# Cross-attention and quantised feed-forward on one core: merge's transposes one tile further back, the first weights and context scaled in one crossing, attention's first transfers released singly

**Trace summary.** The page is one execution under the profiler, slowest core; times in us unless marked ns, Lnnn a source line. Parts: engine busy times, 40 slices in busy tenths (PEclk is TensorE's granted clock), DMA queues, the critical chain, the costliest instruction groups (busy, mean ns, idle before and its releaser), DMA issues. The chain is left out here.

```text
span 3525.3 us, 54775 instructions
## 1 busy us (share of the span) xinstructions
PE 3405.6 (97%) x19242; PEld 1378.8 (39%) x19242; DVE 2489.1 (71%) x4059; ACT 2129.8 (60%) x2518; POOL 1637.1 (46%) x799
## 2 busy tenths in 40 slices
PE   6999998999999999999999999988989999899999
PEld 3444443333333333333333333324434444344444
DVE  6777776777777777777777777736664444577775
ACT  3444442577777777777776777665555555566655
POOL 0000000687887887888878878777631111100000
PEclk9999998899999999999999999999999999999999
DMA  5454444232322323323223233118854544565553
GB/s 200 155 174 166 173 161 131 69 89 67 92 75 81 90 63 89 89 67 91 78 78 91 66 90 91 51 56 296 308 206 179 195 190 183 233 273 239 217 214 119
DMA packets 216195, 491.35 MB, mean 139 GB/s; under 512 B 46210, under 2 KB 79618, under 8 KB 189194
## 3 DMA queue, kind: packets, MB, share of 16 engines
q1 hardware_dynamic: 202944, 438.51, 37.1%
q10 hardware_dynamic: 13056, 50.33, 3.8%
HBM read 251.77 MB, written 186.67 MB: 124 GB/s over the span
## 5 line engine op out<-in xcount | busy, mean ns | idle before, releaser
L927 DVE TENSOR_REDUCE p_half_max<-p_scores 128x1 f32<-128x512 f32 x2048 | 1286.6, 684 | 364.1 <-PE p_scores L1053 349.1
L894 POOL TENSOR_TENSOR p_pair_sum<-p_probT 128x1024 f32<-128x1024 f32 x512 | 1205.5, 2363 | 341.0 <-ACT p_probT L1020 340.8
L1020 ACT ACTIVATE p_probT<-p_scoresT 128x1024 f32<-128x1024 f32 x1024 | 1007.4, 1023 | 321.5 <-PE p_scoresT L1075 215.4
L1053 PE MATMUL p_scores<-p_kq 96*128 96x512 f16 x2048 | 700.2, 387 | 10.2 <-DMA p_kq<-p_hi_lo 10.0
L1072 PE MATMUL p_scoresT<-p_kq 106*128 106x512 f16 x2048 | 641.5, 380 | 6.5 <-ACT p_probT L1020 6.4
L1081 PE MATMUL p_acc<-p_probT,p_v 128*32 128x512 f32 x4112 | 506.7, 599 | 0.0
L1053 PEld LDWEIGHTS p_scores<-p_kq 96*128 96x128 f16 x2048 | 190.4, 97 | 583.0 <-DVE p_half_max L927 339.0
L1546 PE MATMUL p_acc<-p_hi,all_win 128*128 128x512 f16 x1024 | 389.9, 381 | 4.2 <-DVE p_lo L1482 4.2
L1546 PE MATMUL p_acc<-p_lo,all_win 128*128 128x512 f16 x1024 | 389.9, 381 | 0.0
L1495 DVE TENSOR_REDUCE p_high<-p_g 128x1 f32<-128x2048 f32 x64 | 146.3, 2286 | 235.8 <-ACT p_g L1529 235.8
L1529 ACT ACTIVATE p_g<-p_acc,p_b_in,p_alpha 128x512 f32<-128x512 f32 x256 | 193.8, 777 | 163.9 <-PE p_acc L1546 163.8
(11 more groups left out here) (197 smaller groups left out, 4256.1 us busy)
## 6 DMA issues: line engine op xcount, KB each, us to landing
h_s<-p_g SPq DMA_DIRECT2D x64, 1024.0 KB, 3.9
p_h<-h_s SPq DMA_DIRECT2D x64, 1024.0 KB, 8.5
p_kq<-p_hi_lo SPq DMA_DIRECT2D x384, 128.0 KB, 2.4
back_raw<-xnT_s SPq DMA_DIRECT2D x17, 1024.0 KB, 6.8
end_recip<-recip_s SPq DMA_DIRECT2D x65, 256.0 KB
p_x<-x SPq DMA_DIRECT2D x16, 1024.0 KB, 6.8
p_ctx<-ctxT SPq DMA_DIRECT2D x16, 1024.0 KB, 6.9
qT_s<-p_qo SPq DMA_DIRECT2D x16, 1024.0 KB, 4.5
```

Source lines behind the costliest of these rows:

```text
L894: pool.tensor_tensor(pair_sum[:, p, j:j + 2, :], probT[:, p % 2, j:j + 2, 0, :], probT[:, p % 2, j:j + 2, 1, :], ALU.add).then_inc(s_pre, 2)
L927: dve.tensor_reduce(half_max[:, par, j * 4 + n // 2, n % 2:n % 2 + 1], scores[:, u % 3, :], axis=AX.X, op=ALU.max, negate=True).then_inc(s ...
L1020: act.activation(probT[:, p % 2, j, :, :], scoresT[:, j % 2, :, :], ACT.Exp).then_inc(s_exp, 1)
L1053: pe.matmul(scores[:, u % 3, :], kq[par][0:QK, 1, j, (blk % 2 * 4 + qt) * P:(blk % 2 * 4 + qt + 1) * P], kq[par][0:QK, 0, j, half * CH:(ha ...
```

**Timings so far.**

| | before |
|---|---|
| median of three runs | 3525.45 us |
| profiled execution, time / span | 3527.11 us / 3525.3 us |
| granted TensorE clock, mean | 0.986 |
| PE busy | 3405.6 us (97%) |
| DVE / ACT / POOL busy | 2489.1 / 2129.8 / 1637.1 us |
| HBM, mean | 124 GB/s |

**Task.**

```python
x = x + xattn(layernorm(x), ctx, ctx)      # q from layernorm(x), k and v from ctx
#   logits = q k^T / sqrt(32) + log(tril * 1e-9 + 1e-9); softmax; @ v; merged heads @ Wo + bo
x = x + ffn(layernorm(x))
#   W_in, W_out rounded to 8 bits by channel; input and hidden rounded to 16 bits by tensor
#   out = a16(gelu(a16(x) @ w8(W_in) + b_in)) @ w8(W_out) + b_out
```

**Change tried.** Project: the three magnitudes of Wq, Wv and ctx go into three columns of one tile and through one crossing; ScalarE makes the high part of x ahead of the weights' high parts; VectorE makes all low parts of chunk 0, those of ctx included, ahead of the chunk. Attend: the scale of q is computed ahead of the scale of v; the first head's first transfer (high parts alone) leaves when both high parts are there, its second when the low part of k is there, its third when the low part of q is there; GpSimd's five memsets start when both low parts are there. Merge: TensorE's transposes and ScalarE's evacuation of them stand three tiles behind the products in place of two.

```diff
 # project, vector
-            weight_top(0, 0, 0)
+            weight_top(0, 0, first_tops[:, 0:1])
+            weight_top(1, 0, first_tops[:, 1:2])
+            ctx_top(0, 0, first_tops[:, 2:3])
             dve.wait_ge(s_k0, 16)
-            top_down(0, 1)
-            weight_scales(0, 1, slice(0, 1))
-            dve.tensor_scalar(q_factor[:, :], w_inv[:, 0:1], 1 / LN_SCALE, None, ALU.mult).then_inc(s_ws, 1)
-            weight_top(1, 0, 1)
-            top_down(1, 1)
-            weight_scales(1, 1, slice(2, 3))
-            dve.sem_inc(s_ws, 1)
+            top_down(2, 3)
+            weight_scales(2, 2, slice(0, 3, 2))
+            dve.tensor_scalar(q_factor[:, :], w_inv[:, 0:1], 1 / LN_SCALE, None, ALU.mult).then_inc(s_ws, 2)
+            ctx_scale(0, 0, True)
+            x_low(0)
             low_weights(0, 0, 1)
-            x_low(0)
+            low_weights(2, 1, 2)
+            ctx_low(0, 0)
 
             def chunk(n, c, i, first, last):
                 if first:
                     statistics(1, 1)
-                    ctx_top(0, 0)
                     shifts(1)
-                    top_down(2, 1)
-                    low_weights(2, 1, 2)
-                    ctx_scale(0, 0, True)
-                    weight_top(0, 1, 2)
-                    ctx_low(0, 0)
-                    weight_top(1, 1, 3)
+                    weight_top(0, 1, w_top[:, 2:3])
+                    weight_top(1, 1, w_top[:, 3:4])
 # project, scalar
+            x_high(0)
             high_weights(0, 0, 1)
-            x_high(0)
             high_weights(2, 1, 2)
+            ctx_high(0, 0)
...
-                    ctx_high(0, 0)
                     normalise(1, 1)
 # project, tensor
             transposes(0, 0)
-            pe.wait_ge(s_wtop, 1)
-            top_across(0, w_top[:, 0:1], 1)
-            top_back(0, 1)
-            pe.wait_ge(s_ws, 1)
+            pe.sem_inc(s_pe0, 4)
             pe.wait_ge(s_wtop, 2)
-            top_across(1, w_top[:, 1:2], 1)
-            top_back(1, 1)
+            pe.wait_ge(s_ctop, 1)
+            top_across(2, first_tops[:, :], 3)
+            top_back(2, 3)
...
-                        if g == 2:
-                            pe.wait_ge(s_ctop, 1)
-                            pe.wait_ge(s_ws, 2)
-                            top_across(2, c_top[:, :], 1)
-                    top_back(2, 1)
 # attend, sync
-            wait_apart(sync, s_lo, 2)
+            wait_apart(sync, s_split, 4)
             for j in range(4):
                 for r, (k_part, q_part) in enumerate(((0, 2), (1, 2), (0, 3))):
+                    if j == 0 and r > 0:
+                        wait_apart(sync, s_lo, r)
                     sync.dma_start(kq[0][r * HD:(r + 1) * HD, :, j, :],
 # attend, gpsimd
+            pool.wait_ge(s_lo, 2)
             pool.memset(probT[:, 1, :, :, :], 0.0).then_inc(s_init, 1)
 # attend, vector
+            dve.tensor_scalar(sc[:, 9:10], sc[:, 5:6], 1 / math.sqrt(HD), None, ALU.mult).then_inc(s_scale, 1)
             power_scales(dve, link, sc[:, 10:11], o_inv[:, :], acc[:, P + 2:P + 3])
-            dve.tensor_scalar(sc[:, 9:10], sc[:, 5:6], 1 / math.sqrt(HD), None, ALU.mult).then_inc(s_scale, 1)
+            dve.sem_inc(s_scale, 1)
 # merge, scalar
-                if n > 1:
-                    evacuate(n - 2)
+                if n > 2:
+                    evacuate(n - 3)
+            evacuate(TILES - 3)
             normalised(TILES - 1)
 # merge, tensor
-                if n > 1:
-                    transposes(n - 2)
-            transposes(TILES - 2)
-            transposes(TILES - 1)
+                if n > 2:
+                    transposes(n - 3)
+            for n in range(TILES - 3, TILES):
+                transposes(n)
```

More of the change, by code:

```diff
@@ L124, in project @@
         lows = [w_lo[:, o, :, :] for o in range(3)] + [wo_lo[:, :, :]]
-        ident16, ones = m.sb("ident16", [P, P], F16), m.sb("ones", [2, P])
+        ident16, ones = m.sb("ident16", [P, P], F16), m.sb("ones", [3, P])
         bias_q, bias_k, bias_v = m.sb("bq", [P, G]), m.sb("bk", [P, G]), m.sb("bv", [P, D])
@@ L133, in project @@
         w_top, w_scale, q_factor = m.sb("w_top", [P, 4]), m.sb("w_scale", [P, 4]), m.sb("q_factor", [P, 1])
-        tops, c_top, sc = m.sb("tops", [2, 3]), m.sb("c_top", [P, 1]), m.sb("sc", [P, 2, 4])
+        first_tops = m.sb("first_tops", [P, 3])
+        tops, c_top, sc = m.sb("tops", [3, 4]), m.sb("c_top", [P, 1]), m.sb("sc", [P, 2, 4])
         wi, wt = m.sb("wi", [P, 2, D]), m.sb("wt", [P, 2, D])
@@ L262, in top_down, with weight_top @@
                 dve.tensor_scalar(tops[0:n, 1:1 + n], ident[0:n, 0:n], tops[0:n, 0:1], None, ALU.mult).then_inc(s_top, 1)
-            def weight_top(slot, turn, column):
+            def weight_top(slot, turn, out):
                 dve.wait_ge(s_w[slot], turn * 16 + 16)
-                dve.tensor_reduce(w_top[:, column:column + 1], w32[:, slot, :, :], axis=AX.XY, op=ALU.max,
+                dve.tensor_reduce(out, w32[:, slot, :, :], axis=AX.XY, op=ALU.max,
                                   apply_absolute_value=True).then_inc(s_wtop, 1)
@@ L300, in x_low, with ctx_top @@
                     dve.scalar_tensor_tensor(x_lo[:, k, :], tr[:, k, :], LN_SCALE, x_hi[:, k, :], ALU.mult, ALU.subtract).then_inc(s_xlo, 1)
-            def ctx_top(n, c):
+            def ctx_top(n, c, out=c_top[:, :]):
                 dve.wait_ge(s_c[c], (n - c) * 8 + 16)
-                dve.tensor_reduce(c_top[:, :], cx[:, c, :, :], axis=AX.XY, op=ALU.max, apply_absolute_value=True).then_inc(s_ctop, 1)
+                dve.tensor_reduce(out, cx[:, c, :, :], axis=AX.XY, op=ALU.max, apply_absolute_value=True).then_inc(s_ctop, 1)
             def ctx_scale(n, c, first):
@@ L313, in ctx_link @@
                     dve.wait_ge(s_cs, n * 5 + done[0])
-                power_scales(dve, ctx_link, sc[:, c, 0:1], sc[:, c, 1:2], spread[:, P:P + 1])
+                power_scales(dve, ctx_link, sc[:, c, 0:1], sc[:, c, 1:2], spread[:, P + 2:P + 3] if first else spread[:, P:P + 1])
                 which = slice(2, 3) if first else slice(1, 3)
@@ L359, in w_out_tile @@
                               row[:, 2:3], row[:, 3:4], s_step, n * 14 + 7, s_wo)
+            dve.sem_inc(s_top, 4)
             dve.sem_inc(s_shift, 1)
@@ L1011, in _ @@
             act.wait_ge(s_init, 5)
+            act.wait_ge(s_scale, 3)
             for blk in range(BLOCKS):
@@ L1106, in _ @@
             pe.wait_ge(s_init, 5)
+            pe.wait_ge(s_scale, 3)
             for j in range(4):
```

**Predicted.** TensorE was taken to bound nearly the whole span, so its standing still counts: merge 17, project 10 and attend 4.5 us off, 31.5 us in sum; allowing something for the DMA, 3496 us, range 3487 to 3508 us.

**After the run.** Run time went down by 1.2%.

The kernel after takes 3485.51 us (median of four runs, 3485.33 to 3487.32), beside 3526.28 us (3524.34 to 3530.26) for the kernel before: ratio 0.9884, 95% interval 0.9867 to 0.9901, 41 us less.

A forecast was written before the change was run, and what follows sets the result against it.

The forecast's parts named there:

- 2 us for the DMA: Merge: allowance off the 31.5 us sum, since the DMA, 84% busy at 303 GB/s, would rise to some 92%.
- Merge, forecast 17 us: Merge: transposes one tile further back remove most of 23.2 us of waits for normalised rows; 17 us off.
- The other outcome that the forecast feared: Merge saturates the DMA, loads come late, TensorE stops longer at a lower clock: 3534 us; slower by over 0.2% 0.02.
- Project, forecast 10 us: Project: one crossing starts the first product earlier and values follow queries without a stop; 10 us off.
- 3.3 forecast: Project: with one crossing the first product starts at 27 us in place of 30.3 us; 3.3 us off.
- 5.6 forecast: Project: values follow queries without the stop on the third crossing and the split of ctx; 5.6 us off.
- 1.5 forecast: Project: slow clock after the stop before values goes away; about 1.5 us off.
- Attend, forecast 4.5 us: Attend: later memsets, earlier scale and single release cut a wait of 10.0 us; 4.5 us off.
- 2.7 us are the memset, as forecast: Attend: with GpSimd's memsets later, VectorE's 3 x 3 scaling takes some 0.2 us, not 2.92 us; 2.7 us off.
- 1.8 forecast: Attend: the earlier scale gives 0.8 us and the single release about 1 us.

**Why the forecast had the direction right and the gain too small.**

The kernel went from 3526.28 to 3485.51 us, 41 us less, where 29.5 us less were forecast (a sum of 31.5 us, less 2 us for the DMA). All three terms had the right cause. The term that was mis-sized most is merge's, 4.3 us too small; project's was 2.5 us too small, attend's 0.4 us, and the 2 us held back for the DMA were not needed.

**Merge, forecast 17 us, measured 21.3 us in the whole change and 25.1 us alone: the main cause of the result.** Merge makes 64 tiles, four to a chunk. TensorE's transposes stood two tiles behind the products and waited for the normalised rows; three tiles behind, they no longer do. A run with this part alone took 3500.44 us beside 3525.78 us. The forecast priced the waits by the idle time that the profile shows for them: 23.2 us, less 3.3 us in the drain behind the last product and 0.6 us for one more evacuation there, which is 19.3 us. It then took 17 us and gave no reason for the other 2.3 us. That pricing was the step that failed: with a tile counted from start to start, four tiles took 13.92 us before and 12.11 us after, 1.81 us less, while their waits showed 1.17 us. A product of 512 columns shows 0.38 us in the trace, and the next follows 0.216 us after its start; the wait counts from the shown end, so each stop hides 0.16 us. The transposes behind a stop also hold the next product off for 0.49 us and not 0.44 us. The Trainium skill, "TensorE: Matmul & The Clock Gate", section "What happens when you issue a matmul", says that the drain of one matmul overlaps the fill of the next, and so a matmul by itself takes longer than the spacing in a stream. The trace fits this with its spacing of 0.216 us; the 0.38 us is an end that the profile models, so it does not measure the drain.

A second kernel shows the hidden part by itself. With the lag left at two tiles and only ScalarE's order changed, so that the normalised rows come ahead of the next chunk's high parts, merge was 16.1 us shorter and the kernel took 3508.30 us. The tile was then 3.22 us on average with no wait shown between the transposes and the product ahead of them, against 3.03 us with the longer lag. It also shows what the longest tile of before, 4.07 us, was: a wait of the transposes behind ScalarE's 1.1 us of high parts (the first half of the split of the next chunk's attention output), which stood between the layernorm's deviation and the rows.

**What merge gave back.** By 1.81 us a chunk, fifteen chunks would have given 27 us, as an estimate. The forecast held the DMA's share (84%) for the limit and took 2 us off for it. In the trace the stops came back in another place: two long tiles at the start (6.6 and 6.0 us) and one later (5.3 us), together 8.8 us more than three tiles of 3.03 us. Ahead of the first and the third of them ScalarE waited 3.96 and 2.68 us for an attention output, and the evacuation of the transposes behind it. The transfer of that output stood in the queue behind a load of x that waited for its buffer to be stored (115.5 us in 11 waits). The 6.0 us tile shows no wait of the transposes; the granted clock was 0.50 in the 4 us after the stop and 0.75 in the next, 1.00 later.

The later stop is not in every execution. Merge's part alone and the whole change with its memsets put back early lack it, and merge took 213.3 and 213.6 us there, against 217.1 us in the profile of the whole change, which is of the slowest of its four runs. So 21.3 us is the low end of what this part gave.

With the loads of x and of the attention output in the other order merge took 209.6 us and the kernel 3480.71 us, 4.8 us less than the whole change by the medians, with the DMA 96 to 98% busy at 349 to 363 GB/s and TensorE never idle in 150 us. So the order in the queue made the stops, not what the DMA can carry. The other outcome that the forecast feared, a DMA so full that its loads come late and the kernel takes 3534 us, did not come even at that load; that number had been given with no sum behind it.

**Project, forecast 10 us, measured 12.5 us in the whole change and 12.2 us alone.** A crossing carries a largest magnitude across the partitions, over VectorE and TensorE. The first product came at 26.00 in place of 30.27 us (4.3 us; 3.3 forecast), with one crossing in place of two ahead of it, and with ScalarE's split of x (15.6 to 18.6 us) now beside VectorE's search for the maxima (11.2 to 17.9 us); how the 4.3 us divide between the two no run shows. From there to the first product of values it took 13.00 in place of 18.24 us, 5.2 us less (5.6 forecast). From there to the first product of keys it took 12.63 in place of 15.47 us, 2.8 us less (1.5 forecast): before, the stop of 5.6 us was followed by a granted clock of 0.68 and then 0.50 in the two stretches of 4 us from 46 us on, and after, without a stop, the clock stays at 1.00 there.

**Attend, forecast 4.5 us, measured 4.9 us to the first score product.** A 3 x 3 scaling on VectorE took 2.92 us beside a GpSimd memset of 3.52 us and ended with it, and 0.22 us without; with the memsets alone put back to their early place it took 2.81 us again, and the first product stood 2.7 us later. So 2.7 us are the memset, as forecast, and 2.2 us the earlier scale and the single release (1.8 forecast); in the trace ScalarE's split starts 0.75 us sooner behind the crossing, which leaves 1.4 us for the release. The Trainium skill, "SBUF — State Buffer", section "SBUF: two separate sides", describes a port pair that VectorE and GpSimd share as an exclusive lock: VectorE's operations in a two-port mode, or with two inputs in SBUF beside a GpSimd operation that reads, compete for it, and the loser blocks for the whole instruction. The trace agrees in that the scaling ended with the memset (592.78 and 592.77 us), while no run here shows which port it used. Not every operation is held up: the eleven of one to two columns that followed in the same chain ran beside the next memset and took 0.15 to 0.21 us each, as they did with no memset beside them. With attend's part alone the kernel gained only 3.0 us: the head was 4.9 us shorter, but later stretches took 2.0 us more together. Why is open.

**The range.** The parts alone gave 25.3, 12.2 and 3.0 us, 40.5 us, and together 41 us: the sums agree. By stage they agree less closely, since merge shows 21.3 us in the whole change and 25.1 us alone, and attend's 4.9 us came to 3.0 us alone. The range had 12 us up and 9 us down; its lower end left no room for a term of 17 us that could be 25.

**What to carry to other kernels.**

Price a wait of TensorE by the spacing of its work, start to start in tiles with and without the wait, and not by the idle time that the profile shows: that left out some 0.2 us for every stop here, a third of the loss (0.64 of 1.81 us a chunk), and showed nothing at all where 0.2 us a tile was lost. Before a stage is re-timed to run faster, look at what stands ahead of each load in its queue: two loads in the other order took another 4.8 us off the kernel here, once TensorE's own waits were gone. And keep GpSimd's large memsets away from short chains on VectorE whose every step is on the critical path; one operation of such a chain cost 2.7 us here. Where a stage is read from a single profile, compare it with the other kernels that share its code: merge's time differed by 4 us between them.

**What the runs showed of the hardware that was not expected.**

The DMA carried 363 GB/s over 50 us of merge (98% busy), beside products that never stopped; the 84% of before left room for the whole of that, and whether it carries more no run here shows. A 3 x 3 operation on VectorE was stretched from 0.22 to 2.92 us by a memset on GpSimd, while two scalings of 128 x 1024 elements on VectorE took 2.48 us together with no memset beside them, and 2.48 us with three memsets of 0.52 us beside them.
